# A graph network with a state-space scan: 172 of 452 graph steps moved from the scan into the count, the rank and the projections before it

**Profiler page.** How to read it: one execution, slowest core, us unless ns; L and a number is a source line. 1 busy time by engine, 2 the same in 40 slices (tenths; PEclk the granted TensorE clock), 3 DMA queues, 4 the chain that set the end, 5 groups by cost and what they waited for, 6 DMA issues and landing times. The chain is left out here.

```text
span 6229.3 us, 114645 instructions
## 1 busy us (share of the span) xinstructions
PE 4229.5 (68%) x20568; PEld 2679.0 (43%) x20569; DVE 3830.1 (61%) x9319; ACT 2644.3 (42%) x6554; POOL 3433.2 (55%) x3545
## 2 busy tenths in 40 slices
PE   4650375788788888888887476646776667767674
PEld 3540132454444444444544365524444444444442
DVE  4879465788888888888886477743333333333334
ACT  3029445777777777777774355510000000000000
POOL 0001102777777777777774111037777777777774
PEclk8555677999999999999998788867667776777766
DMA  4011233444444444444434211133333333333334
GB/s 129 19 51 34 77 104 127 116 110 121 121 121 120 121 120 120 121 121 121 120 108 122 86 48 44 39 91 106 107 106 106 106 106 106 106 106 106 106 106 144
DMA packets 292938, 630.67 MB, mean 101 GB/s; under 512 B 65889, under 2 KB 176750, under 8 KB 292751
## 3 DMA queue, kind: packets, MB, share of 16 engines
q0 software_dynamic: 170032, 475.60, 28.0%
q1 hardware_dynamic: 122847, 154.43, 7.6%
HBM read 552.39 MB, written 77.40 MB: 101 GB/s over the span
## 5 line engine op out<-in xcount | busy, mean ns | idle before, releaser
L1038 POOL DMA_INDIRECT ring<-row_d,idx_stage x1812 | 1760.8, 972 | 896.6 <-issue 495.7
L2018 POOL DMA_INDIRECT ring<-row_d,idx_stage x1612 | 1528.7, 948 | 651.5 <-issue 490.1
L2103 PE MATMUL psAcc<-ring,sel 128*128 x3424 | 1417.0, 560 | 637.9 <-SPq L2049 515.5
L2103 PEld LDWEIGHTS psAcc<-ring,sel 128*128 128x128 f32 x3424 | 839.7, 269 | 1214.9 <-issue 1086.8
L2083 DVE TENSOR_TENSOR acc<-acc,psAcc 128x260 f32 x856 | 364.2, 426 | 1288.5 <-PE psAcc L2103 1262.2
L1148 PE MATMUL psAcc<-wrow,sel 128*128 128x260 f32 x3616 | 1006.8, 401 | 0.5 <-DVE wrow L1135 0.5
L2030 ACT COPY idx_stage<-src_tbl 128x2 uint32 (+1 forms) x806 | 154.2, 192 | 1882.3 <-SPq L2054 1851.4
L1148 PEld LDWEIGHTS psAcc<-wrow,sel 128*128 128x128 f32 x3616 | 631.9, 192 | 235.9 <-DVE wrow L1135 144.6
L1135 DVE TENSOR_TENSOR wrow<-ring,psW 128x780 f32<-128x780 f32 (+2 forms) x900 | 622.6, 692 | 1.0 <-ACT psW L1128 1.0
L1356 PE MATMUL psY<-hc,ident 128*128 128x448 f32 x896 | 463.1, 599 | 224.0 <-DVE hc L1301 223.5
L1048 ACT ACTIVATE square<-iota_b,dst_tbl 128x128 bf16<-128x128 bf16 x1820 | 580.9, 392 | 0.0
(11 more groups left out here) (333 smaller groups left out, 5945.0 us busy)
## 6 DMA issues: line engine op xcount, KB each, us to landing
ring<-row_d,idx_stage POOLq DMA_INDIRECT x3424
xg<-in_x SPq DMA_DIRECT2D x14, 896.0 KB, 7.4
row_d<-rg SPq DMA_DIRECT2D x7, 924.0 KB, 5.0
row_d<-acc SPq DMA_DIRECT2D x7, 910.0 KB
h_d<-hg SPq DMA_DIRECT2D x7, 896.0 KB, 8.9
keys<-key_d SPq DMA_DIRECT2D x1, 6272.0 KB, 18.3
xs<-hs_d SPq DMA_DIRECT2D x14, 448.0 KB, 5.1
sz_d<-sz SPq DMA_DIRECT2D x14, 448.0 KB
```

The source lines that it names most:

```text
L1038: pool.indirect_dma_start(ring[:, u, t, :], None, row0_d, bass.IndirectOffsetOnAxis(idx_stage[:, u, t:t + 1], 0)).then_inc(gathered[u], 16)
L2018: pool.indirect_dma_start(ring1[:, u, t, :], None, row1_d, bass.IndirectOffsetOnAxis(idx1[:, u, t:t + 1], 0)).then_inc(gathered1[u], 16)
L2103: ins = pe.matmul(psAcc[:, p, 0:ROW], sel1[:, p, t, :], ring1[:, dyn(chunk % SLOTS1, 1), t, :].rearrange("p a r -> p (a r)"), start=(t == ...
```

**Old kernel.**

- median of 3 runs: 6223.68 us (6223.46 to 6227.82)
- profiled execution: 6231.14 us, span 6229.3 us
- granted TensorE clock, mean: 0.808
- busy: TensorE, VectorE, ScalarE, GpSimd: 4229.5, 3830.1, 2644.3, 3433.2 us

**Reference program.**

```python
proj = (x @ gat_w.T).reshape(n, NH, FOUT)
e = leaky_relu(s_src[src] + s_tgt[tgt], 0.2)
exp_e = exp(e - max(e))
denom = segment_sum(exp_e, tgt)
agg = segment_sum(proj[src] * (exp_e / (denom[tgt] + 1e-16))[:, :, None], tgt)   # the graph steps
...
deg = segment_sum(ones(E), src)                       # the count
perm = argsort(deg + deg_noise, stable=True)          # the rank
y = _mamba(x[perm], ...)                              # projections, then the scan
...
def _mamba(xs, ...):
    xc, z = split(xs @ in_proj_w.T)
    xc = silu(conv(xc)); dbc = xc @ x_proj_w.T
    dt = softplus(dbc[:, :16] @ dt_proj_w.T + dt_proj_b)
    step: h = exp(dt*A) * h + dt*xc*B;  y = h @ C     # 6,250 tokens, 256 channels, 16 states
    ...
```

**Modification.** The graph steps begin with the count. 67 run in it (two blocks of the count beside most of them), 49 in the rank (one per key tile) and 56 in the projections (four per token tile). The remaining 280 stay in the scan, five for every eight units, whose 64 units for a pair of token tiles are now written out one by one. The rank is done by VectorE alone and one-sided: each tile of keys is compared with the tiles from its own on, and TensorE sums the columns of the comparisons for the later tiles' ranks. The second, slightly lowered copy of the keys goes away. The scatter of the rows follows the rank in seven groups, between gathers. To make room, the weighted rows have two buffers instead of four, the projections' transposes one PSUM bank instead of two and their products two instead of four, with some tiles reused.

```diff
+HISTS = ET // HB                  # 124
+LOOP_C = (HISTS - 4) // 8         # 15
+KEYED = 4 + 4 * LOOP_C            # 64
+RANKED = KEYED + 3                # 67
+PROJ = RANKED + NT                # 116
+LEAD = 4
+MAIN = PROJ + LEAD + 4 * (NTT - 1)  # 172
+UNITS = 2 * S                     # 32
+PER = (STEPS - MAIN) // NTT       # 20
+turn_of = lambda n: n * 5 % 8 < 5
...
-        wrow = sb("wrow", [P, 4, KT, ROW], F32, scan_ctx)
+        wrow = sb("wrow", [P, 2, KT, ROW], F32, scan_ctx)
...
+            def act_step(self, act, j, u):
+                self.weights(act, j, u % 2)
+                self.stage_idx(act, j + 4, u % 4)
+                self.prepare(act, j, u)
+            def pe_step(self, pe, j, u):
+                self.sum_edges(pe, j - 1, (u + 3) % 4, 0, 2)
+                self.turn(pe, j + 2, (u + 2) % 4)
+                self.sum_edges(pe, j - 1, (u + 3) % 4, 2)
+                self.target_scores(pe, j + 2, u % 2)
+            def dve_step(self, dve, j, u, quad, first=None, second=None, third=None):
+                tile = self.tile_of(dve, j - 2)
+                self.scores_start(dve, j + 1, (u + 1) % 2, (u + 1) % 4, quad)
+                if first:
+                    first()
+                self.scores_add(dve, j + 1, (u + 1) % 2)
+                self.evacuate(dve, j - 2, u % 2, tile)
+                self.scores_leaky(dve, j + 1, (u + 1) % 2)
+                if second:
+                    second()
+                self.scores_max(dve, j + 1, (u + 1) % 2)
+                if third:
+                    third()
+                self.weigh(dve, j, u % 4)
...
# the count, VectorE and TensorE
-                        with dve.Fori(0, ET // HB // 2) as i:
-                            for u in range(2):
...
+                        with dve.Fori(1, LOOP_C + 1) as q:
+                            for u in range(4):
+                                b = q * 8 - 4 + 2 * u
+                                gat.dve_step(dve, q * 4 + u, u, q + (u + 1) // 4, lambda: hot_low(b, 0), lambda: hot_high(b, 0),
+                                             lambda: both(b + 1, 1))
...
+                        with pe.Fori(1, LOOP_C + 1) as q:
+                            for u in range(4):
+                                gat.pe_step(pe, q * 4 + u, u)
+                                for k in range(2):
+                                    count(q * 8 - 4 + 2 * u + k, k)
...
# the rank: GpSimd, VectorE, TensorE
+                        for a in range(NT):
+                            gat.gather(pool, RANKED + 4 + a, (RANKED + a) % 4)
+                            if a % G == 0 and a >= G:
+                                scatter(a // G - 1)
+                        scatter(NG - 1)
...
+                        def compare(a):
+                            dve.wait_ge(col_done, ONE + a)
+                            dve.tensor_scalar(less[:, a % 2, a * P:NP], keys[:, a * P:NP], key[:, a:a + 1], 0.0, ALU.is_lt,
+                                              ALU.add, accum_out=rk[:, 0, a:a + 1]).then_inc(less_ready, 1)
...
+                        for a in range(NT):
+                            j = RANKED + a
+                            gat.dve_step(dve, j, j % 4, (j + 1) // 4, lambda: compare(a), lambda: ties(a))
+                            if a % G == G - 1:
+                                ranks(a // G)
...
+                            gat.pe_step(pe, j, j % 4)
+                            pe.wait_ge(less_ready, ONE + a + 1)
+                            pe.wait_ge(rank_out, ONE + (a + 1) // G)
+                            for b in range(a + 1, NT):
+                                ins = pe.matmul(psR[:, b:b + 1], less[:, a % 2, b * P:(b + 1) * P], ones_b[:, :],
+                                                start=False, stop=False, skip_group_check=True)
...
# the projections, TensorE; VectorE and ScalarE have four steps per tile in the same way
-            psT = ps("psT", [P, 2, 512], F32, c)
-            psX = ps("psX", [P, 4, 512], F32, c)
+            psT = ps("psT", [P, 512], F32, c)
+            psX = ps("psX", [P, 2, 512], F32, c)
...
                         if t + 1 < NTT:
+                            step(j)
                             project(t + 1, 1)
-                        if t + 2 < NTT:
-                            turn(t + 2)
+                            step(j + 1)
...
+                        if t + 2 < NTT:
+                            turn(t + 2, 0)
+                        if t + 1 < NTT:
+                            step(j + 2)
+                        if t + 2 < NTT:
+                            turn(t + 2, 1)
+                        if t + 1 < NTT:
+                            step(j + 3)
...
# the scan
-                            with eng.Fori(0, S // 2) as s2:
-                                body(pair, par, tt, s2, tt * (S // 2) + s2)
+                            k = 0
+                            for n in range(UNITS):
+                                unit(par, tt, n, k if turn_of(n) else None)
+                                k += turn_of(n)
...
+                        if k is not None:
+                            gat.pe_step(pe, tt * PER + MAIN + k, k)
+                        pe.wait_ge(m["unit_done"], ONE + done + 1)
+                        pe.matmul(psY[:, n % 2, 0:T], ident[:, :], hc[:, n % 2, :], start=False, stop=False,
+                                  skip_group_check=True).then_inc(m["hc_free"], 1)
```

More of the change, by code:

```diff
@@ new lines, in build, with _, hot_low, hot_high @@
+        with ExitStack() as c:
+            scope[0] = c
+            gat = Gat(psAcc, psS, ps("psW", [P, 512], F32, c))
+            key = sb("key", [P, NT], F32, c)
+            keys = sb("keys", [P, NP], F32, c)
+            tri = sb("tri", [P, P], F32, c)
+            hist_in = [sem("src_loaded"), sem("noise_loaded")]
+            dl, oh_ready, hist_done, hist_end, noiseT = (
+                sem("dl_c"), sem("oh_ready"), sem("hist_done"), sem("hist_end"), sem("noiseT"))
+            key_ready, keyT_done, keyT_copied, key_stored, keys_loaded, zero_ready, max_cleared = (
+                sem("key_ready"), sem("keyT_done"), sem("keyT_copied"), sem("key_stored"), sem("keys_loaded"),
+                sem("zero_ready"), sem("max_cleared"))
+            with ExitStack() as c2:
+                src_all = sb("src_all", [P, ET], I32, c2)
+                part_all = sb("part_all", [P, ET], I32, c2)
+                lo = sb("lo", [P, ET], BF16, c2)
+                hi = sb("hi", [P, ET], BF16, c2)
+                noise = sb("noise", [NT, P], F32, c2)
+                kT = sb("kT", [NT, P], F32, c2)
+                iota_t = sb("iota_t", [P, P, HB], BF16, c2)
+                oh_lo = sb("oh_lo", [P, 2, P, HB], BF16, c2)
+                oh_hi = sb("oh_hi", [P, 2, NT, HB], BF16, c2)
+                zero_b = sb("zero_b", [P, NT], BF16, c2)
+                psH = ps("psH", [P, 512], F32, c2)
+                psK = ps("psK", [P, 2, 512], F32, c2)
+                nc.all_engine_barrier()
+                with nc.Block() as block:
+                    @block.sync
+                    def _(sp):
+                        sp.dma_start(src_all[:, :], io["src"].rearrange("c e -> (c e)").rearrange("(p q) -> p q", p=P)
+                                     ).then_inc(hist_in[0], 16)
+                        sp.dma_start(noise[:, :], io["noise"]).then_inc(hist_in[1], 16)
+                        sp.wait_ge(keyT_copied, ONE + 1)
+                        sp.dma_start(key_d.rearrange("(t p) -> t p", p=P), kT[:, :]).then_inc(key_stored, 16)
+                        sp.wait_ge(key_stored, ONE + 16)
+                        sp.dma_start(keys[:, :], key_d.partition_broadcast(P)).then_inc(keys_loaded, 16)
+                    @block.gpsimd
+                    def _(pool):
+                        for u in range(4):
+                            gat.gather(pool, u, u)
+                        with pool.Fori(1, LOOP_C + 1) as q:
+                            for u in range(4):
+                                gat.gather(pool, q * 4 + u, u)
+                        for j in range(KEYED, RANKED + 4):
+                            gat.gather(pool, j, j % 4)
+                    @block.scalar
+                    def _(act):
+                        for u in range(4):
+                            gat.stage_idx(act, u, u)
+                        for u in range(3):
+                            gat.select(act, u, u)
+                        gat.copy_turned(act, 0, 0)
+                        gat.weights(act, 0, 0)
+                        gat.copy_turned(act, 1, 1)
+                        gat.stage_idx(act, 4, 0)
+                        gat.prepare(act, 0, 0)
+                        for u in range(1, 4):
+                            gat.act_step(act, u, u)
+                        with act.Fori(1, LOOP_C + 1) as q:
+                            for u in range(4):
+                                gat.act_step(act, q * 4 + u, u)
```

(196 more changed lines are left out.)

840 lines of the change are left out of this document (321 added, 519 removed).

**Effect.** The edit cost 5.2% of the run time.

| | before | after |
|---|---|---|
| median | 6225.75 us (4 runs, 6223.46 to 6230.58) | 6548.26 us (4 runs, 6546.55 to 6552.93) |
| ratio | | 1.0518, 95% interval 1.05 to 1.0536 |
| profiled span | 6229.3 us | 6544.7 us |

The account below looks back on a forecast made before the run. The prediction took GpSimd's gathers to fill the scan; 500 us saved there and 20 us of prologue, less 370 us added in front, were put at about 140 us net: 6,085 us, 5,950 to 6,240 in 8 of 10 cases.

Parts of the forecast that it names:

- The scan becomes 1,790 us, 500 us less: Scan: with 172 steps moved forward a token tile takes 128 us, the scan 1,790 instead of 2,291 us.
- the 4.3 us: Scan: time put on a unit with a graph step once the wait for gathered rows is gone.
- the front as predicted: Stages before the scan: early steps add 155 us in the count, 35 in the rank, 180 in the projections.
- the wait for gathered rows: Scan: VectorE waits 0.85 us for the gathered rows, a wait left out of the stepped unit's estimate.
- GpSimd fills the scan: Scan: four gathers of 0.95 us, each 0.30 us after the last, make 5.0 us per step; a unit takes 5.11 us.
- The count grows by 155 us: Count: 2.4 us of VectorE work beside two 1.6 us blocks, some 5.5 us per step, 355 instead of 200 us.
- The rank adds 35 us: Rank: with the load of keys some 375 us, where 340 us passed until the projections could begin.
- The prediction's 375 us: Rank with the load of keys: gathers and scatters take 6.25 us of GpSimd per step, some 375 us together.
- The projections add 180 us: Projections: four steps per tile and the engines' mutual waits make a tile some 34 us instead of about 22.
- The rival named in the prediction: Woven stages: in-order engines wait for each other, 172 steps add 3.6 us each (620 us), 6,325 us; slower given 0.14.
- The prediction's last sum: Whole kernel: 520 us saved less 370 us added, given as about 140 us net.

**Why the prediction was wrong.**

**The main cause.** Moving a graph step forward cost more than it freed. With 168 of the 172 early steps left out the kernel took 6001.92 us, with them 6548.26 us: 546 us, or 3.25 us per step in the count, the rank and the projections. The scan gave back 163 us (14 token tiles of 163.6 us became 14 of 152.0 us), 0.97 us for each of the 168 steps that left it, and the new form of the rank 72 us. With the clock held up by matmuls of zeros in TensorE's waits the scan gave back 14 x (163.6 - 136.6) = 378 us, 2.25 us per step, and the kernel took 6338.07 us, still 1.8% slower than before. So 210 of the 322 us by which the change made the kernel slower go with the fall of the clock in the scan. The rest stays, as a step costs more in front than it frees in the scan at either clock.

**"The scan becomes 1,790 us, 500 us less": the step that failed most, by 337 us.** It stood on three terms: 3.25 us for a unit without a graph step, 4.3 us for one with, and 3 us for the end of a token tile. Counted in the trace of the changed kernel, from the end of one unit's last VectorE instruction to the end of the next unit's, a unit without a step took 3.09 us, one with a step 5.50 us, and a tile's end 4.8 us (20 x 5.50 + 12 x 3.09 + 4.8 = 151.9). So the term that failed is the 4.3 us: by the same count a unit took 5.02 us before, and the steps that stayed became slower, not faster. With the front as predicted (350 us more, the prologue counted) this scan alone would have left the kernel some 190 us slower, by estimate. The clock and a wait made the term so large.

**The clock: 216 of the 337 us.** In a unit without a step TensorE waits some 2.5 us for VectorE's product, and the granted clock fell from 0.99 to 0.82 over the scan. The same matmuls (the sum of a product into y, the broadcast of B and C for two units, the edge sum), 1.00, 0.54 and 1.04 us long, then took 1.86, 0.95 and 1.94 us. With no steps in the scan the clock was 0.51, the 1.2 GHz level, and a tile took 3.94 us per unit; with TensorE's waits filled it was 1.00, and 3.30 us per unit. Filling the waits with matmuls of zeros brought the changed kernel's scan to a clock of 0.98 and its tile from 152.0 to 136.6 us: 14 x 15.4 = 216 us. The Trainium skill, "TensorE: Matmul & The Clock Gate", section "HAM oscillation — how this bites in real kernels", says that a TensorE which computes in bursts between waits for DMA falls back to its slow clock at each of them. This trace agrees, with waits for VectorE: 0.82 against 0.98 with the waits filled.

**The wait: the other 120 us.** At the clock of 0.98 a unit with a step still took 4.87 us, by the same count, one without 2.86 us and a tile's end 4.95 us: 20 x 0.57 - 12 x 0.39 + 1.95 = 8.7 us per tile over the prediction's terms. VectorE's own work was 82% of the 5.11 us of a unit before, 4.2 us, so 4.3 us left next to nothing for waits. The prediction took away the wait for gathered rows and put nothing in its place; it had the wait for the broadcast matmul in the units without a step alone. In the changed kernel VectorE waits for it in units with a step too: that matmul starts only after the products of both units before it, behind a sum matmul. Of the units with a step, the first of a pair, which need a new broadcast, took 6.0 to 6.4 us there, the second 4.5 to 4.6 us. With TensorE kept busy VectorE still waited 177 us for the broadcast in 1,880 us of scan, against 38.5 us in 2,285 us before. Issuing the broadcast ahead of that sum matmul, at the low clock, took 194 us off this wait and 74 us off the kernel, since VectorE then waited 107 us more for ScalarE. The written-out units with two buffers of weighted rows are a small part: with all steps in the scan of the kernel before they made a tile 165.8 instead of 163.6 us. What they cost beside 20 steps was not measured apart.

**"GpSimd fills the scan": right, and not enough.** Four gathers at 1.25 us are 5.0 of the 5.11 us of a unit, and VectorE did wait for them (130 us in the scan, beside 232 us put down to ScalarE's weights). But GpSimd's time lay beside a scan that takes 126.2 us per tile, at its own low clock, with no steps at all, or 105.7 us with the clock held up. 32 steps added 37 or 58 us to it; the 58 us compare scans at nearly full clock, 1.8 us per step. A saturated engine told how many steps fit, not what a step is worth.

**"The count grows by 155 us": it grew by 208.** The prediction priced a step by VectorE, 2.4 us beside two blocks of 1.6 us. GpSimd set the time instead. Its gathers took longer than in the scan; the groups are, in the order count, rank, projections, scan (count of gathers | busy us, mean ns | idle before):

```profile
L566 POOL DMA_INDIRECT ring<-row_d,idx_stage x262 | 326.7, 1247 | 79.8 <-issue 78.9 <-DVE wrow L663 0.9
L566 POOL DMA_INDIRECT ring<-row_d,idx_stage x187 | 177.7, 950 | 116.0 <-issue 95.2 <-DVE wrow L663 18.0 <-ACT idx_stage L607 2.7
L566 POOL DMA_INDIRECT ring<-row_d,idx_stage x223 | 267.6, 1200 | 249.5 <-DVE wrow L663 159.5 <-issue 89.7 <-ACT idx_stage L607 0.3
L566 POOL DMA_INDIRECT ring<-row_d,idx_stage x1108 | 1077.1, 972 | 1060.6 <-DVE wrow L663 585.4 <-issue 474.6 <-ACT idx_stage L607 0.6
```

In the count 326.7 us busy and 79.8 us between gathers fill the 405 us of the stage, 4 x (1.25 + 0.30) = 6.2 us per step, and VectorE waited 90 us for the rows, in 61 waits. A step beside two blocks was therefore 6.2 us, not 5.5.

**"The rank adds 35 us": it added 97.** The new rank alone, without steps, took 246.7 us from the count to the projections, 72 us less than before; the 52 steps in this stretch (49, and the last three of the count) then added 169 us, 3.2 us each. The prediction's 375 us for the keys and the 49 key tiles was met (611 to 985 us). The stretch from there to the first projection matmul at 1022 us, with the last scatter, was not in its sum. It also read as one stretch of 340 us a row whose 337.3 us is the sum of 12 waits of TensorE; the one between the stages was 312.1 us.

**"The projections add 180 us": they added 188, in a stage that before also held the scan's prologue of some 20 us.** So 56 steps cost about 208 us, 3.7 us each. The halved transposes and products were not the cost by themselves: without steps, but with that prologue, the stage took 352.7 us, against 354.8 us.

**The rival named in the prediction**, that the early steps add 3.6 us each in place of some 2.1, was near what happened in front (3.25 us), but it kept the scan's saving of 500 us, so its 6,325 us was too low as well. The prediction's last sum has a slip of its own: 520 less 370 is 150 us and not 140, 10 of the 463 us by which it missed.

**What to carry to other kernels.**

Before work is moved out of a stage, measure what it adds there: run the stage without it and take the difference; how busy its slowest engine is does not tell. Work that fills another engine's waits can be cheap: a step cost 1.8 us in the scan before and 3.25 us in front. Here it also kept TensorE at its upper clock, and the steps that stayed behind became slower by losing it, 5.50 us per unit after 5.02. Price the work in its new place by every engine's in-order sum there, with that place's own durations, and compare the two prices per unit moved before anything is rewritten.

**What the runs showed of the hardware that was not expected.**

Matmuls of zeros that only fill waits made the kernel 210 us faster: the clock in the scan went from 0.82 to 0.98, without graph steps from 0.51 to 1.00.

A gather keeps GpSimd longer beside some VectorE instructions. The recurrence of the scan runs on VectorE with one input (d_bx) in SBUF in the first unit of a pair, and with that input in PSUM (psBC) in the second. From the scan of the changed kernel:

```profile
2507.11 1.15 DVE L1402 TENSOR_TENSOR_SCAN hseq<-d_a,state,psBC 128x448 f32<-128x448 f32 x1 [0.58 <-ACT d_a L1369]
...
2507.46 0.94 POOL L566 DMA_INDIRECT ring<-row_d,idx_stage  x1 [0.30 <-issue]
...
2520.51 1.15 DVE L1402 TENSOR_TENSOR_SCAN hseq<-d_a,state,d_bx 128x448 f32<-128x448 f32 x1
...
2521.01 1.40 POOL L566 DMA_INDIRECT ring<-row_d,idx_stage  x1 [0.30 <-issue]
```

Of the gathers in this scan that overlapped the recurrence by 0.4 us or more, the 101 beside the form with d_bx took 1.24 us on average and up to 1.72 us; the 220 beside the form with psBC took 0.94 us, none more than 0.96 us. The Trainium skill, "SBUF — State Buffer", section "Who interferes with whom", says that a VectorE instruction with two SBUF inputs contends with a GpSimd instruction that reads SBUF. The trace agrees, 1.24 against 0.94 us. The means of 1.25 and 1.20 us in the count and the projections, where many VectorE instructions have two inputs in SBUF, against 0.95 us in the rank fit it too, but no run separated them from the rest of those stages.
